# A wider rotation of PSUM banks and a new order of stages in a fused two-layer transformer kernel

**Profile.** How to read it: one execution, slowest core, us unless ns; L and a number is a source line. 1 busy time by engine, 2 the same in 40 slices (tenths; PEclk the granted TensorE clock), 3 DMA queues, 4 the chain that set the end, 5 groups by cost and what they waited for, 6 DMA issues and landing times.

```text
span 1288.5 us, 28804 instructions
## 1 busy us (share of the span) xinstructions
PE 1215.0 (94%) x10216; PEld 704.0 (55%) x10216; DVE 912.4 (71%) x2442; ACT 915.3 (71%) x1233; POOL 648.0 (50%) x866
## 2 busy tenths in 40 slices
PE   5878999999999999999999999999998888889998
PEld 3334454545454545454454545454534366789998
DVE  5327888888887887888888888787867664345554
ACT  2333787878787878787787878787775657667775
POOL 3451646463646465554646463746462201148885
PEclk8897999999999999999999999999995699999999
DMA  7260506243342516060505153342506310025542
GB/s 243 66 129 21 110 23 148 54 86 78 61 95 45 117 30 128 12 130 21 118 23 116 42 98 75 64 99 41 124 21 203 78 58 14 16 45 61 62 59 26
DMA packets 93236, 97.89 MB, mean 76 GB/s; under 512 B 12840, under 2 KB 73000, under 8 KB 92712
## 3 DMA queue, kind: packets, MB, share of 16 engines
q1 hardware_dynamic: 80248, 86.41, 30.1%
q0 software_dynamic: 12416, 8.99, 5.5%
q10 hardware_dynamic: 432, 0.66, 0.1%
HBM read 69.12 MB, written 26.30 MB: 74 GB/s over the span
## 4 chain that ended last, share of the span: by engine, by line
PE 82%; DVE 6%; issue 4%; ACT 4%; POOL 3%; DMA 1%; ACTq 0%; SPq 0%; DVEq 0%; POOLq 0%
PE PS L632 11%; PE PS L665 10%; PE PS L468 10%; PE PS L516 10%; PE PS L598 6%; PE PS L617 6%; PE PS L676 5%; PE PS L449 4%; PE PS L607 2%; PE PS L482 2%; PE PS L492 2%; PE PS L583 2%; PE PS L460 2%; ACT flow L787 2%; PE PS L540 1%
## 5 line engine op out<-in xcount | busy, mean ns | idle before, releaser
L1224 POOL TENSOR_SCALAR_AFFINE_SELECT flow<-flow 128x256 f32<-128x256 f32 (+1 forms) x448 | 194.3, 448 | 460.0 <-ACT flow L787 456.5
L787 ACT ACTIVATE flow<-PS 128x1024 f32<-128x1024 f32 x320 | 319.0, 1029 | 87.2 <-PE PS L617 86.6
L1045 DVE TENSOR_REDUCE nm<-PS 128x2 f32<-128x1024 f32 x128 | 153.6, 1220 | 65.9 <-PE PS L583 65.6
L632 PE MATMUL PS<-flow 128*32 128x512 f32 (+3 forms) x2048 | 183.9, 455 | 1.8 <-POOL flow L1224 0.8
L516 PE MATMUL PS<-early,down 128*128 128x512 f32 x288 | 156.7, 635 | 6.4 <-POOL early L1211 5.4
L1211 POOL TENSOR_TENSOR early<-early 128x512 f32<-128x512 f32 x128 | 158.4, 1267 | 4.8 <-DMA early<-gate_rows 4.4
L468 PE MATMUL PS<-xnT,up 128*128 128x512 f32 x288 | 151.5, 627 | 4.0 <-DVE at L964 3.8
L778 ACT COPY qp<-PS 2x1024 f16<-2x1024 f16 x128 | 128.5, 1004 | 31.7 <-PE PS L607 29.9
L665 PE MATMUL PS<-xsT,w1s 128*128 128x128 f32 x1152 | 142.5, 277 | 2.2 <-DVE act L1146 2.2
L1248 POOL DMA_INDIRECT out_y<-X,rowu x72 | 112.1, 1556 | 62.2 <-ACT X L831 46.5
L1047 DVE TENSOR_REDUCE nm<-PS 128x2 f32<-128x768 f32 x128 | 121.8, 952 | 26.3 <-PE PS L583 26.1
(11 more groups left out here) (169 smaller groups left out, 2113.8 us busy)
## 6 DMA issues: line engine op xcount, KB each, us to landing
early<-gate_rows SPq DMA_DIRECT2D x128, 256.0 KB, 4.9
qp<-relay_q SPq DMA_DIRECT2D x64, 128.0 KB
kp<-relay_k SPq DMA_DIRECT2D x64, 128.0 KB
xsb<-xs SPq DMA_DIRECT2D x72, 65.0 KB, 1.9
relay_k<-qkh SPq DMA_DIRECT2D x32, 128.0 KB, 2.3
out_y<-X SPq DMA_DIRECT2D x16, 256.0 KB, 2.4
early<-in_w SPq DMA_DIRECT2D x1, 4096.0 KB, 15.6
relay_q<-qkh SPq DMA_DIRECT2D x16, 128.0 KB, 2.3
```

The costliest lines, as they stand in the source:

```text
L632: ins = pe.matmul(m.PS[32 * j:32 * j + 32, m.PV, kt * P:], m.vst[b % 2][:, kt, 4 * g + j, :], m.pt[:, r, k * L + o:k * L + o + L - kt * P] ...
L787: act.activation(m.pt[:, n % RING, :], m.PS[:, i:i + 2, :].rearrange("p k c -> p (k c)"), ACT.Exp, scale=1.0 / SCALE).then_inc(s["exp"], 1)
L1045: dve.tensor_reduce(nm[:, 3, 2 * n:2 * n + 2], ps, AX_X, ALU.max, negate=True).then_inc(s["max"], 1)
L1224: ins = pool.affine_select(part, part, [[0, part.shape[1]], [1, P]], ALU.is_ge, nothing, base=0, channel_multiplier=-1)
```

**Timings so far.**

| | before |
|---|---|
| median of 3 runs | 1286.83 us (1284.19 to 1288.1) |
| the profiled execution | 1289.76 us, span 1288.5 us |
| TensorE matmul busy | 1215.0 us (94%) |
| VectorE busy | 912.4 us (71%) |
| ScalarE busy | 915.3 us (71%) |
| GpSimd busy | 648.0 us (50%) |
| chain that ended last | TensorE 82%, VectorE 6%, issue 4%, ScalarE 4%, GpSimd 3%, DMA 1% |

**Reference program.**

```python
xn = _layernorm(x)
x = x + _L0_attn_ref(xn, ...) + _L0_ffn_ref(xn, ...)   # linear attention, 16 heads of 8; 16 routed experts of 64, top 4, gelu
xn = _layernorm(x)
x = x + _L1_attn_ref(xn, ...) + _L1_ffn_ref(xn, ...)   # rope, causal softmax attention; 8 experts of 512, top 1, silu(a) * g
```

**Change tried.**

1. Until the first expert tile, all stages but `value` share the banks 0, 1, 2, 3, 5, 6 and 7. A stage takes the bank that was taken longest ago, where a bank of a pair that is whole counts as three steps younger; a `max` or `score` takes the pair whose younger bank is oldest, out of (0, 1), (2, 3) and (5, 6), and waits for both of its banks. From the first expert tile on, pairs are (0, 1) and (2, 3) and the turning bank is 7, as before.
2. Every stage of a batch has a new place, as do `w1`, `w2`, `tables`, `pads` and the stages of the first 31 expert tiles. The places of the later tiles are the old ones.
3. `hidden` waits for both of its banks on tiles 0 and 22.

```diff
 def banks(order):
-    turns, free, held = [5, 6, 7], [None] * 8, None
-    work, snext = {}, 0
+    turns, free, held = [], [None] * 8, None
+    work, age, whole, pairs = {}, [0] * 8, [True] * 8, list(PAIRS)
...
     def take():
-        at = turns.pop(0)
-        if at == held:
-            turns.append(at)
-            at = turns.pop(0)
-        turns.append(at)
+        if turns:
+            return turns[0]
+        at = min((at for at in (0, 1, 2, 3, 5, 6, 7) if at != held),
+                 key=lambda at: age[at] + (SPLIT if at < 7 and whole[at] else 0))
+        for one in PAIRS:
+            if at in one:
+                whole[one[0]] = whole[one[1]] = False
+        touch(at)
         return at
+
+    def take_pair():
+        got = min((one for one in pairs if held not in one), key=lambda one: max(age[one[0]], age[one[1]]))
+        for at in got:
+            touch(at)
+            whole[at] = True
+        return got
...
         if name in ("max", "score"):
-            work[stage] = [(snext, free[snext])]
...
+            got = take_pair()
+            work[stage] = [(at, free[at]) for at in got]
...
         if name == "turned":
             if i == 0:
-                turns = [7]
+                turns, pairs = [7], [(0, 1), (2, 3)]
...
     def score_banks(stage):
-        i, freed = work[stage][0]
-        if freed:
-            pe.wait_ge(s[freed[0]], freed[1])
+        for _, freed in work[stage]:
+            if freed:
+                pe.wait_ge(s[freed[0]], freed[1])
+        i = work[stage][0][0]
         return m.PS[:, i:i + 2, :]
...
 FIRST = placed(
-    kvr=[-46.06, -45.49, -45.47, -44.47],
-    up=[-41.39, -40.75, -39.38, -39.28, -38.32, -38.21, -36.98, -35.24, -34.52],
+    kvr=[-45.529, -45.224, -45.147, -44.779],
+    up=[-42.121, -40.89, -39.137, -39.128, -38.606, -38.24, -35.641, -35.267, -34.845],
...
 LAST = placed(
-    w1=[-19.5],
-    w2=[-4.5],
-    tables=[-12.4, -11.2, -10, -8.8, -7.6, -6.4],
-    pads=[-11],
+    w1=[-24.542],
+    w2=[-7.253],
+    tables=[-12.723, -10.007, -8.43, -7.377, -5.507, -5.223],
+    pads=[-15.333],
```

More of the change, by code:

```diff
@@ L125 @@
 FIRST = placed(
-    stats0=[-57.67],
-    norm0=[-48.66],
-    xnT0=[-46.31],
-    kvr=[-46.06, -45.49, -45.47, -44.47],
-    up=[-41.39, -40.75, -39.38, -39.28, -38.32, -38.21, -36.98, -35.24, -34.52],
[L131 to L137, removed]
-SECOND = placed(
[L139 to L153, removed]
@@ L154 @@
-ATTENTION = placed(
[L155 to L166, removed]
@@ L170 @@
-LAST = placed(
-    w1=[-19.5],
-    w2=[-4.5],
-    tables=[-12.4, -11.2, -10, -8.8, -7.6, -6.4],
-    pads=[-11],
-    load=[-5, -5, -5, -5, -5, -5, -5, -5, -5, -5, -5, -5, 0.05, 1.35, 2.65, 3.95, 5.25, 6.55, 7.85, 9.15, 10.45,
[4 rows of a table removed]
-    staged=[-1.8, -0.5, 0.8, 2.1, 3.4, 4.7, 6, 7.3, 8.6, 9.9, 11.2, 12.5, 13.8, 15.1, 16.4, 17.7, 19, 20.3, 21.6,
[3 rows of a table removed]
-    rows=[-1, 0.3, 1.6, 2.9, 4.2, 5.5, 6.8, 8.1, 9.4, 10.7, 12, 13.3, 14.6, 15.9, 17.2, 18.5, 19.8, 21.1, 22.4, 23.7,
[3 rows of a table removed]
-    turned=[-1.45, -0.15, 1.15, 2.45, 3.75, 5.05, 6.35, 7.65, 8.95, 10.25, 11.55, 12.85, 14.15, 15.45, 16.75, 18.05,
[4 rows of a table removed]
-    hidden=[0, 1.3, 2.6, 3.9, 5.2, 6.5, 7.8, 9.1, 10.4, 11.7, 13, 14.3, 15.6, 16.9, 18.2, 19.5, 20.8, 22.1, 23.4,
[3 rows of a table removed]
-    outputs=[1.45, 2.75, 4.05, 5.35, 6.65, 7.95, 9.25, 10.55, 11.85, 13.15, 14.45, 15.75, 17.05, 18.35, 19.65, 20.95,
[4 rows of a table removed]
-    scatter=[25, 25.4, 25.8, 26.2, 26.6, 27, 27.4, 27.8, 28.2, 28.6, 29, 29.4, 29.8, 30.2, 30.6, 31, 31.4, 31.8, 32.2,
[3 rows of a table removed]
+    stats0=[-58.056],
@@ new lines @@
+    norm0=[-47.697],
+    xnT0=[-46.452],
+    kvr=[-45.529, -45.224, -45.147, -44.779],
+    up=[-42.121, -40.89, -39.137, -39.128, -38.606, -38.24, -35.641, -35.267, -34.845],
+    q=[-43.088],
+    kv=[-41.786],
+    route0=[-42.92],
+    gate=[-41.339],
+    attn0=[-39.89],
+    gT=[-39.808],
+    at0T=[-37.985])
+SECOND = placed(
+    down=[-36.119, -34.794, -34.658, -33.11, -31.203, -28.748, -28.651, -27.482, -27.404],
+    gated=[-37.039, -35.874, -35.071, -34.203, -32.871, -30.816, -30.636, -30.14],
+    x1=[-27.135],
+    stats1=[-27.08],
+    norm1=[-26.15],
+    xnT1=[-24.913],
+    rope=[-24.037, -22.839],
+    parts=[-23.489, -21.227],
+    relay=[-16.948],
+    v=[-17.03],
+    logits=[-23.135],
+    route1=[-20.57],
+    expert=[-19.449],
+    ranks=[-17.363],
+    sort=[-17.956, -17.126, -15.469, -13.272])
@@ new lines @@
+ATTENTION = placed(
+    score=[0.136, 0.317, 2.113, 3.464, 6.729, 7.947, 8.312, 9.325, 12.802, 13.027, 13.839, 13.885, 14.393, 14.738,
+           15.34, 15.414, 15.725, 16.293, 16.685, 19.123],
+    max=[-8.024, -7.779, -6.775, -3.717, -2.764, -1.649, -0.335, 0.669, 0.858, 2.194, 3.747, 3.854, 4.78, 4.832,
+         5.535, 6.645, 8.164, 9.588, 10.382, 11.853],
+    mparts=[-1.701, 2.763, 8.152, 11.865],
+    mrows=[-0.907, 4.845, 10.945, 12.852],
+    value=[2.415, 6.832, 10.813, 12.924, 13.63, 14.754, 15.259, 15.543, 16.443, 18.775, 19.884, 20.203],
+    sums=[14.509, 20.293],
+    heads=[16.121, 21.762],
+    mT=[23.443],
+    out=[24.697],
+    store=[24.072])
@@ new lines @@
+LAST = placed(
+    w1=[-24.542],
+    w2=[-7.253],
+    tables=[-12.723, -10.007, -8.43, -7.377, -5.507, -5.223],
+    pads=[-15.333],
+    load=[-13.847, -12.442, -9.471, -8.581, -7.816, -7.53, -4.536, -3.971, -2.056, -1.95, 0.422, 1.537, 2.368, 2.455,
[4 rows of a table added]
+    staged=[-2.961, -2.346, 1.837, 2.275, 3.696, 3.964, 4.764, 5.87, 7.021, 8.258, 10.466, 12.542, 13.328, 14.813,
[4 rows of a table added]
+    rows=[-4.63, -3.796, -1.532, 2.373, 2.374, 2.443, 2.648, 3.015, 5.71, 9.017, 11.543, 12.093, 12.956, 14.758,
[4 rows of a table added]
+    turned=[-3.068, 0.16, 2.158, 2.45, 3.492, 5.324, 5.541, 6.547, 7.976, 8.78, 12.131, 13.079, 14.377, 15.304,
[5 rows of a table added]
+    hidden=[-0.129, 2.097, 2.505, 4.022, 5.17, 6.263, 7.816, 8.978, 11.852, 12.657, 13.055, 14.245, 15.16, 16.21,
[4 rows of a table added]
+    outputs=[0.832, 3.936, 4.435, 5.872, 7.18, 9.877, 10.667, 12.604, 12.78, 14.05, 14.964, 16.268, 17.811, 19.337,
[5 rows of a table added]
+    scatter=[19.333, 20.585, 21.394, 22.582, 23.523, 24.269, 24.927, 26.051, 26.581, 27.449, 28.473, 29.006, 29.605,
[4 rows of a table added]
@@ L224, with touch @@
 TWO = ("attn0", "rope")
+PAIRS = ((0, 1), (2, 3), (5, 6))
+SPLIT = 3
+PAIRED = (0, NBETWEEN + NBETWEEN % 2)
 def banks(order):
-    turns, free, held = [5, 6, 7], [None] * 8, None
-    work, snext = {}, 0
+    turns, free, held = [], [None] * 8, None
+    work, age, whole, pairs = {}, [0] * 8, [True] * 8, list(PAIRS)
+    def touch(at):
+        age[at] = max(age) + 1
     def take():
-        at = turns.pop(0)
-        if at == held:
-            turns.append(at)
-            at = turns.pop(0)
-        turns.append(at)
-        return at
+        if turns:
[6 more added lines that the diff above has]
+        touch(at)
+        return at
+    def take_pair():
[4 more added lines that the diff above has]
+        return got
     for stage in order:
@@ L243, in banks @@
         if name in ("max", "score"):
-            work[stage] = [(snext, free[snext])]
-            free[snext] = ("max", b * G * NU + i + 1) if name == "max" else ("exp", b * NS + i + 1)
-            free[snext + 1] = free[snext]
-            snext = (snext + 2) % 4
+            got = take_pair()
+            work[stage] = [(at, free[at]) for at in got]
+            for at in got:
+                free[at] = ("max", b * G * NU + i + 1) if name == "max" else ("exp", b * NS + i + 1)
         if name == "sums":
@@ L253, in banks @@
         if name == "down" and i == NC - 1:
-            free[held], held = ("yT", b + 1), None
+            free[held] = "yT", b + 1
+            touch(held)
+            held = None
         if name in FREED:
@@ L269, in banks @@
             at = 5 if i < NBETWEEN or i % 2 else 0
-            work[stage] = [(at, free[at])]
+            work[stage] = [(at, free[at]), (at + 1, free[at + 1])]
             free[at] = free[at + 1] = "glu", i + 1
@@ L661, in hidden @@
         pe.wait_ge(s["xsT"], n + 1)
-        bank(("hidden", 0, n))
+        for k in range(2 if n in PAIRED else 1):
+            bank(("hidden", 0, n), k)
         at = work[("hidden", 0, n)][0][0]
```

**Estimate beforehand.** The prediction took TensorE as the bound in the steady part, busy 199.41 of 200 us, so gains come only where it waits. It summed 5 + 3 + 4 = 12 us off 1286.83, so 1275.0 us, range 1254.0 to 1297.0.

**Effect.** The kernel needs nearly the same time, 0.35% less.

| | before | after |
|---|---|---|
| median of 20 runs each | 1288.49 us (1284.09 to 1292.33) | 1284.05 us (1279.3 to 1289.45) |
| ratio after / before | | 0.9965 (95% interval 0.9954 to 0.9976) |
| profiled execution, span | 1289.76, 1288.5 us | 1282.23, 1280.7 us |

The kernel became faster by 4.4 us, 0.35%.

A forecast was written before the change was run, and what follows sets the result against it.

The forecast's parts named there:

- the likelier side: The whole kernel becomes faster, given 0.6, against 0.17 for within 0.3% and 0.23 for slower.
- the join: Last batch's attention meets first expert tiles: holes may fill, avoiding half clock; a fifth of up to 20 us, 4 us.
- The middle: Steady batches: shorter eviction waits where the chain leaves TensorE, 0.3 to 0.5 us in each of some 12 periods, 5 us.
- The idle waits: Up projections' 3.8 us wait for the first attention's bank mostly goes, 13.7 us for first normalisations stays; 3 us counted.
- The way to a slower time: More holes at the join, half clock 20 us longer, costing 10 us; the middle gives nothing: 1297 us, chance 0.23.

**Why the prediction was right in its direction and wrong in its size.**

The forecast was 12 us less than 1286.83 us, 1275.0 us; measured were 4.4 us less, 1284.05 us against 1288.49 us. The time lies within the range of 1254 to 1297 us, and the change is faster by 0.35% as the likelier side had it, but it brought little more than a third of the gain. The step that failed is in the sum of the join, where the last batches' attention meets the first expert tiles: only waits that the new order takes away were priced there, and one that it makes was put at nothing.

**The main cause.** The change is worth about 11 us, and 6.4 us of that are lost again in one hole of the last batches. From 932.5 to 940.2 us three VectorE instructions on 16 elements a partition take 7.7 us instead of 1, because GpSimd runs products and masks without a gap beside them, and TensorE idles 6.5 us for the bank that VectorE has to empty. With the statistics of the last batch computed once more, which puts the two engines back into step, the kernel took 1277.7 us; with GpSimd's products of the last batch cut to a sixteenth of their columns it took 1274.7 us. In both the three instructions took about 1 us and the stretch of the hole 53.2 and 52.9 us, as before the change, for 59.8 us. With the same cut one batch earlier, away from the hole, the hole stayed and the kernel took 1281.0 us. The page "SBUF — State Buffer" of the Trainium skill, section "Who interferes with whom", says that VectorE shares its second pair of SBUF ports with GpSimd, that the pair is locked for a whole instruction, and that a VectorE instruction with two SBUF inputs contends with a GpSimd one that reads SBUF. The trace agrees for the last of the three, which has two inputs in SBUF (5.11 us for the usual 0.23 to 0.72), and shows more than a wait for one instruction: it stood behind seven GpSimd instructions in a row. That it is these ports was not tested; the runs show that a gap in GpSimd's queue, or another phase of the two engines, removes the wait.

**The middle: 5 us forecast, 3.2 us in the two traces.** The forecast had TensorE as the bound of the part in which every batch repeats the same pattern, with 0.3 to 0.5 us to be had in each period. That TensorE binds there and that little is to be had was right. A batch's period went from 60.50 to 60.29 us, a fifth of a microsecond instead of 0.3 to 0.5 (and of 60.5 us, not some 62). The mechanism was only half right. The premise was that the change can win only where TensorE waits: over ten periods its idle time rose from 1.65 to 8.65 us while they became 2.1 us shorter, so what gives the 0.2 us stays open. The banks are not what gives: with the old order and the new rotation the period grew to 60.9 us and the kernel took 1296.1 us, since scores then wait for banks that other stages use; the forecast had named this wait and given it no price. Nor are the places: with the old rotation they gave 71.7 us and 1437.7 us. Each part alone makes the kernel slower; the rotation is what allows the new order. "More banks, fewer waits" was too simple a reading of a rotation: which stage waits for whose eviction depends on the order that it was chosen with.

**The idle waits: 3 us forecast.** The forecast counted on TensorE's waits at the start, for a bank and for the first normalisations. The 3.8 us of the up projections are gone, to 0.0, and the 13.7 us of the first normalisations stayed, 13.6 us; both as said. But removed waits are not removed time: the first batch ends 1.2 us earlier in the traces, and that end lies between 196.0 and 201.0 us in five profiles with this same start, so even the 1.2 us can't be told from scatter. The step that failed here is to count idle time that goes as time that the whole kernel saves.

**The join: 4 us forecast, 3.4 us in the two traces, by two large terms of opposite sign.** The granted clock was at half for 51.2 us between 900 and 1200 us before and 27.3 us after, and the time behind batch 13, in three stretches up to the last tile, fell by 7.2, 0.6 and 2.2 us, 10 us together, two and a half times the term. The new places of the expert weights' load, the tables and the first tiles carry these 10 us: with the old ones put back, the clock was at half for 51.2 us again, and the kernel took 1306.3 us. That it is the clock is shown only in part. With the new rotation and every old place it was at half for 30.7 us only, and the same three stretches took 3.3 us longer than before the change; and of the 22 us that the old places cost, the 23.9 us more at half clock can be at most 12 (an estimate, half of them). The forecast gave the join a fifth of a possible 20 us and nothing but the clock; holes count there as well. What the sum did not have at all was a new wait of VectorE behind GpSimd, 6.6 us. This is the step that failed and that made the forecast miss: a reordering was priced by the waits that it may take away, and nothing was set aside in the sum for one that it makes. The way to a slower time that the forecast named, more holes at the join, was the true one, but the longer half clock that it went with did not come.

**The rest.** The three terms as traced, 3.2, 1.2 and 3.4 us, add up to 7.8 us, the difference of the two profiled executions. Twenty runs of each put it at 4.4 us. The spread of either kernel is 8 to 10 us, so that a profile pair can't settle 3 us. In the traces it is the start that scatters: among the five profiles with these places of the batches the end of the first batch lies between 196.0 and 201.0 us, while the steady period is 60.3 us in each, and the stretches behind batch 13 take 294.8 to 295.0 us in the four that have the new places of the tiles too. Without the hole the kernel is 10.8 us faster than before, close to the 12 us of the forecast; that is luck, as the join gave 10 us for 4, the middle 3.2 for 5, and the start nothing that can be told from scatter.

**On the clock.** Before, TensorE was 8.84 us busy of 10 from 960 to 970 us, with a hole of 0.9 us, and had one of 1.3 us more just before the clock fell at 971.7 us. The clock then stayed at half until 1019.5 us. After, it fell within the wait of 6.5 us, at 938.5 us, for 6.8 us only (0.74 from 940 to 950 us), and none of the four falls that follow up to 1200 us is longer. The page "TensorE: Matmul & The Clock Gate" of the Trainium skill, Part 1, says that the throttled state is the default and activity releases it; the trace agrees only in part. The long fall ended behind a stretch of 9.95 us busy of 10, but a stretch as dense in the profile, 9.80 us busy of the 9.80 from 972.0 us, had not ended it. Why it lasted 47.8 us while TensorE was 35.58 us busy of the 42 from 975 us wasn't isolated.

**What to carry to other kernels.**

When several in-order engines follow one list, a rotation of buffers and an order are one choice: test neither alone and expect no sum of their effects. When a reordering moves a kernel less than its parts promise, compare the stretches where the periodic pattern breaks, the first and the last batches, one by one: a gain of 10 us and a loss of 6.6 us stood side by side here. Look there for instructions that take ten times their usual duration; a dummy stage that keeps two engines in step, or a gap in GpSimd's queue, can be worth more than the work that it costs (6.4 us here for 1.3 us on each of the two engines).

**What the runs showed of the hardware that was not expected.**

A VectorE instruction of 0.2 us can stand behind several GpSimd instructions, not one: it took 5.11 us while GpSimd went through seven masks and products back to back, and ended 0.09 us after the last of them. In the steady part the same meeting costs 0.5 us in every batch (0.72 for 0.23 us), which is nearly invisible in sums. Whether the short instructions slip in ahead or fall behind goes with 0.33 us of phase: against the start of GpSimd's indirect DMA the first of them starts 0.40 to 0.41 us later in each of the three profiles with the hole, and 0.07 to 0.08 us later in the steady part and in the kernel where 1.3 us of unused work had put the engines back into step.
